# One matmul stream for A, router and W over y in three chunks of columns, and router scratch in PSUM

## The diff under test

A, router and W now lie in one tile of 1168 columns and are multiplied in three chunks of 390, 390 and 388 columns. The first goes to `ps_h` (A and router in columns 0 to 143, then 246 columns of W), the others to the two banks of `ps_f`, each with all eight steps before the next. The LoRA product of the first 246 columns overwrites `ps_h` from column 0; the x2 update is split into four. The exponentials and kept probabilities of the router move from SBUF to columns of `ps_h`, and the scaling by the inverse sum moves into the one-hot product, so one small operation goes.

```diff
--- before.py
+++ after.py
@@ -17,6 +17,7 @@
 ER = E * R
 NR = 2 * E - 1
 AR = ER + NR + 1
+W_CUTS = (246, 636)
 TOPK = int(2 * np.log(L))
 assert TOPK == 9
 LN_EPS, EPS, C_CLAMP, LORA_SCALE = 1e-5, 1e-6, 0.5, 2.0
@@ -121,8 +122,7 @@
         y = zr
         x1, x2 = sb("x1", [P, D]), sb("x2", [P, D])
         yh, yl = sb("ln_x1_t_hi", [P, KT, P], FR), sb("ln_x1_t_lo", [P, KT, P], FR)
-        wh, wl = sb("w_hi", [P, KT, D], FR), sb("w_lo", [P, KT, D], FR)
-        arh, arl = sb("ar_hi", [P, KT, AR], FR), sb("ar_lo", [P, KT, AR], FR)
+        arwh, arwl = sb("ar_w_hi", [P, KT, AR + D], FR), sb("ar_w_lo", [P, KT, AR + D], FR)
         bh, bl = sb("b_hi", [P, D], FR), sb("b_lo", [P, D], FR)
         gbias = sb("gbias", [P, D])
         rbb = sb("router_bias", [P, NR])
@@ -143,9 +143,8 @@
         lg, lg2 = sb("logits", [P, NR]), sb("logits_less_8", [P, NR])
         lm = sb("logits_top8", [P, 8])
         nlm = sb("neg_logit_max", [P, 1])
-        pe_, psum_ = sb("p_exp", [P, NR]), sb("p_sum", [P, 1])
+        psum_ = sb("p_sum", [P, 1])
         pinv = sb("p_inv", [P, 1])
-        pm = sb("p_kept", [P, NR])
         poh = sb("p_onehot", [P, E, NR])
         ewt = sb("expert_w", [P, E])
         hw = sb("h_w", [P, ER])
@@ -155,6 +154,7 @@
         ps_h = pb("ps_h", HALF)
         ps_a, ps_b = pb("ps_a", D), pb("ps_b", D)
         ps_t = pb("ps_t", HALF)
+        pe_, pm = ps_h[:, HALF - 4 * R:HALF - 4 * R + NR], ps_h[:, HALF - 2 * R:HALF - 2 * R + NR]
 
         consts_in, gates_in, small_in, gbias_in = sem("consts_in"), sem("gates_in"), sem("small_in"), sem("gbias_in")
         c_in, xq_in, xr_in = sem("c_in"), sem("xq_in"), sem("xr_in")
@@ -179,10 +179,15 @@
         dve_t, dve_y, dve_r = sem("dve_t"), sem("dve_y1"), sem("dve_r")
         pool_x, pool_y = sem("pool_x"), sem("pool_y1")
 
-        SPLITS = [(w_t[k], D, wh[:, k, :], wl[:, k, :]) for k in range(KT)]
+        EDGES = (0, AR + W_CUTS[0], AR + W_CUTS[1], AR + D)
+        W_OUT = (ps_h[:, AR:EDGES[1]], ps_f[:, 0:EDGES[2] - EDGES[1]], ps_f[:, HALF:HALF + EDGES[3] - EDGES[2]])
+        LORA_OUT = ps_h[:, 0:W_CUTS[0]]
+        W_COLS = (slice(0, W_CUTS[0]), slice(W_CUTS[0], W_CUTS[1]), slice(W_CUTS[1], D))
+
+        SPLITS = [(w_t[k], D, arwh[:, k, AR:AR + D], arwl[:, k, AR:AR + D]) for k in range(KT)]
         SPLITS += [(b_t, D, bh[:, :], bl[:, :])]
-        SPLITS += [(ar_t[:, 0:KT // 2, :], KT // 2 * AR, arh[:, 0:KT // 2, :], arl[:, 0:KT // 2, :]),
-                   (ar_t[:, KT // 2:KT, :], KT // 2 * AR, arh[:, KT // 2:KT, :], arl[:, KT // 2:KT, :])]
+        SPLITS += [(ar_t[:, 0:KT // 2, :], KT // 2 * AR, arwh[:, 0:KT // 2, 0:AR], arwl[:, 0:KT // 2, 0:AR]),
+                   (ar_t[:, KT // 2:KT, :], KT // 2 * AR, arwh[:, KT // 2:KT, 0:AR], arwl[:, KT // 2:KT, 0:AR])]
 
         STAGES = [zi, x1, x2, zr]
         SPLITS_AT = (4, 8)
@@ -270,7 +275,7 @@
                 sp.dma_start(vn[s][0:1, :], ks[0:1, :]).then_inc(vi_copied, 16)
 
             def store(b):
-                sp.wait_ge(x2_r, b + 1)
+                sp.wait_ge(x2_r, 4 * (b + 1))
                 sp.nop(nofuse=True)
                 sp.dma_start(x2_dram[b], x2[:, :]).then_inc(x2_out, 16)
 
@@ -424,7 +429,7 @@
 
             def router_exp(b):
                 act.wait_ge(lm_r, b + 1)
-                nc.scalar.activation(pe_[:, :], lg[:, :], ACT.Exp, bias=nlm[:, 0:1],
+                nc.scalar.activation(pe_, lg[:, :], ACT.Exp, bias=nlm[:, 0:1],
                                      accum_out=psum_[:, 0:1]).then_inc(pexp, 1)
 
             def corr_exp(b, h):
@@ -438,7 +443,7 @@
             def ht_out(b):
                 act.wait_ge(ht_mm, b + 1)
                 if over(b, 1):
-                    act.wait_ge(lora_mm, b)
+                    act.wait_ge(lora_mm, 3 * b)
                 nc.scalar.activation(hth[:, :], ps_t[:, 0:P], ACT.Copy).then_inc(ht_hi, 1)
 
             def vr_out(b, s):
@@ -536,7 +541,7 @@
 
         @block.vector
         def _(dve):
-            chy, cht, chr_ = Chain(dve, dve_y, 2), Chain(dve, dve_t, 7), Chain(dve, dve_r, 8)
+            chy, cht, chr_ = Chain(dve, dve_y, 2), Chain(dve, dve_t, 7), Chain(dve, dve_r, 7)
 
             def setup():
                 n = [0]
@@ -683,18 +688,16 @@
                 dve.wait_ge(pexp, b + 1)
                 chr_.add(nc.vector.reciprocal(pinv[:, :], psum_[:, :]))
 
-            def keep_probs():
-                chr_.wait()
-                chr_.add(nc.vector.tensor_scalar(pm[:, :], lg2[:, :], NEG_TEST, pinv[:, 0:1], ALU.is_lt, ALU.mult))
-
             def kept_probs():
                 chr_.wait()
-                chr_.add(nc.vector.tensor_tensor(pm[:, :], pm[:, :], pe_[:, :], ALU.mult))
+                chr_.add(nc.vector.scalar_tensor_tensor(pm, lg2[:, :], NEG_TEST, pe_,
+                                                        ALU.is_lt, ALU.mult))
 
             def probs_of_experts():
                 chr_.wait()
-                chr_.add(nc.vector.tensor_tensor(poh[:, :, :], onehot[:, :, :],
-                                                 pm[:, :].unsqueeze(1).to_broadcast([P, E, NR]), ALU.mult))
+                chr_.add(nc.vector.scalar_tensor_tensor(poh[:, :, :], onehot[:, :, :], pinv[:, 0:1],
+                                                        pm.unsqueeze(1).to_broadcast([P, E, NR]),
+                                                        ALU.mult, ALU.mult))
 
             def expert_weights():
                 chr_.wait()
@@ -715,11 +718,18 @@
                 nc.vector.tensor_tensor(htl[:, :], ps_t[:, 0:P], hth[:, :].bitcast(FP),
                                         ALU.subtract).then_inc(ht_lo, 1)
 
-            def x2_step(b):
-                dve.wait_ge(lora_mm, b + 1)
+            def x2_main_0(b):
+                dve.wait_ge(ar_mm, b + 1)
                 dve.wait_ge(x1b_r, b + 1)
-                nc.vector.scalar_tensor_tensor(x2[:, :], ps_f[:, :], tg[:, 1:2], x2[:, :],
+                nc.vector.scalar_tensor_tensor(x2[:, W_COLS[0]], W_OUT[0], tg[:, 1:2], x2[:, W_COLS[0]],
                                                ALU.mult, ALU.add).then_inc(x2_r, 1)
+
+            def x2_step(b, n):
+                dve.wait_ge(lora_mm, 3 * b + n + 1)
+                if n == 0:
+                    dve.wait_ge(x2_r, 4 * b + 1)
+                nc.vector.scalar_tensor_tensor(x2[:, W_COLS[n]], LORA_OUT if n == 0 else W_OUT[n], tg[:, 1:2],
+                                               x2[:, W_COLS[n]], ALU.mult, ALU.add).then_inc(x2_r, 1)
 
             def period(b, s):
                 if at(b, -2):
@@ -746,7 +756,6 @@
                     neg_max(b + 1, 1)
                 if has(b - 1):
                     inverse_exp_sum(b - 1)
-                    keep_probs()
                     kept_probs()
                     probs_of_experts()
                     expert_weights()
@@ -757,6 +766,7 @@
                     parts(b, s, 1)
                 if has(b - 1):
                     ht_low(b - 1)
+                    x2_main_0(b - 1)
                 if has(b + 1):
                     top_8(b + 1, 1)
                     less_8(0)
@@ -776,7 +786,9 @@
                     inverse_sums()
                     less_9(1)
                 if has(b - 1):
-                    x2_step(b - 1)
+                    x2_step(b - 1, 0)
+                    x2_step(b - 1, 1)
+                    x2_step(b - 1, 2)
                 if at(b, -2):
                     split_weights((0, SPLITS_AT[0]))
                 if at(b, -1):
@@ -852,44 +864,43 @@
             def transpose_y(b):
                 for h in range(2):
                     pe.wait_ge(y_r, 2 * b + h + 1)
-                    if over(b, 1) and h == 1:
-                        pe.wait_ge(ht_lo, b)
+                    if over(b, 1):
+                        if h == 0:
+                            pe.wait_ge(x2_r, 4 * (b - 1) + 2)
+                        else:
+                            pe.wait_ge(ht_lo, b)
                     for k in range(4):
                         ins = nc.tensor.transpose((ps_h, ps_t)[h][:, blk(k)], y[:, blk(4 * h + k)],
                                                   cst[:, IDENT - N_SPLIT, :])
                     ins.then_inc(yt_mm, 1)
 
-            def a_and_router(b):
-                pe.wait_ge(yt_lo, 2 * b + 1)
-                if not over(b, 1):
-                    pe.wait_ge(stage_lo, len(SPLITS))
-                for k in range(KT):
-                    if k == KT // 2:
+            def ar_and_w(b, n, ks):
+                if n == 0:
+                    pe.wait_ge(yt_lo, 2 * b + 1)
+                    if not over(b, 1):
+                        pe.wait_ge(stage_lo, len(SPLITS))
+                elif ks[0] == 0 and over(b, 1):
+                    pe.wait_ge(x2_r, 4 * (b - 1) + n + 2)
+                out = ps_h[:, 0:EDGES[1]] if n == 0 else W_OUT[n]
+                for k in ks:
+                    if n == 0 and k == KT // 2:
                         pe.wait_ge(yt_lo, 2 * b + 2)
```

(46 more changed lines are left out.)

## What the kernel has to compute

```python
def _L0_ffn_ref(x, base_W, base_b, router_W, router_b, A, B, expert_map):
    # x 16 x 128 x 1024; base_W 1024 x 1024; router_W 15 x 1024; A 8 x 16 x 1024; B 8 x 1024 x 16
    base_out = jnp.einsum('btd,od->bto', x, base_W) + base_b
    logits = jnp.einsum('btd,nd->btn', x, router_W) + router_b
    probs = jax.nn.softmax(logits, axis=-1)
    topk_p, topk_i = jax.lax.top_k(probs, E)
    mapped = expert_map[topk_i]
    onehot = (mapped[..., None] == jnp.arange(E)).astype(x.dtype)
    w = jnp.einsum('btk,btke->bte', topk_p, onehot)
    h = jnp.einsum('btd,erd->bter', x, A)
    lora = jnp.einsum('bter,eor->bto', h * w[..., None], B) * SCALING
    return base_out + lora
...
x = x + jnp.tanh(g_xattn[0]) * _L0_xattn_ref(_layernorm(x, axis=-1), ctx_4096, ctx_4096)
x = x + jnp.tanh(g_ffn[0]) * _L0_ffn_ref(_layernorm(x, axis=-1), L0_ffn_base_W, ...)
x = x + jnp.tanh(g_xattn[1]) * _L1_xattn_ref(ctx_4096, _layernorm(x, axis=-1), ctx_4096)
x = x + jnp.tanh(g_ffn[1]) * _L1_ffn_ref(_layernorm(x, axis=-1), L1_ffn_W, ...)
```

## Baseline

| what | value |
|---|---|
| median time, 3 runs | 1352.11 us |
| the profiled execution's own time, and its span | 1351.0 us, 1349.2 us |
| busy over the span: PE, DVE, ACT, POOL | 93%, 73%, 54%, 44% |
| 300.00 to 333.40 us (first half): busy us of PE, DVE, ACT, POOL | 33.40, 29.07, 20.19, 17.12 |
| the same stretch: granted TensorE clock | 1.00 |
| first matmul into `ps_h` of two successive batches | 300.41 us and 331.39 us |

### Its profile

How to read it: one execution, slowest core, us unless ns; L and a number is a source line. 1 busy time by engine, 2 the same in 40 slices (tenths; PEclk the granted TensorE clock), 3 DMA queues, 4 the chain that set the end, 5 groups by cost and what they waited for, 6 DMA issues and landing times.

```text
span 1349.2 us, 23351 instructions
## 1 busy us (share of the span) xinstructions
PE 1250.0 (93%) x7360; PEld 1086.9 (81%) x7360; DVE 981.4 (73%) x2243; ACT 726.8 (54%) x1449; POOL 598.7 (44%) x583
## 2 busy tenths in 40 slices
PE   3589999999999999577999999999999999999975
PEld 2467888888888877466999999999899999999965
DVE  2788888888888886278686668667876776677642
ACT  5755565665565532066665556555655665565521
POOL 3555555555555533243444345434543454345310
PEclk8699999999999999789999999999999999999997
DMA  6322333332222220332021101110111111111000
GB/s 239 110 71 87 98 90 103 118 105 86 86 86 86 86 55 34 135 98 95 17 63 48 47 31 62 47 47 31 62 46 42 36 62 34 46 45 63 1 16 32
DMA packets 42683, 92.64 MB, mean 69 GB/s; under 512 B 4752, under 2 KB 22288, under 8 KB 42640
## 3 DMA queue, kind: packets, MB, share of 16 engines
q1 hardware_dynamic: 42640, 92.11, 21.4%
HBM read 62.67 MB, written 16.78 MB: 59 GB/s over the span
## 4 chain that ended last, share of the span: by engine, by line
PE 40%; DVE 10%; issue 5%; ACT 2%; POOL 0%; DVEq 0%; DMA 0%; POOLq 0%; ACTq 0%
PE ps_t L1548 6%; PE ps_f L83 6%; PE ps_f L85 6%; PE ps_f L84 6%; PE ps_o L83 3%; PE ps_o L85 3%; PE ps_o L84 3%; DVE neg_row_max L1369 3%; PE ps_s L83 3%; PE ps_s L84 3%; PE ps_s L85 2%; DVE probs_t_lo L1383 2%; DVE bn L1335 1%; DVE x L1391 1%; DVE y_t_lo L1396 1%
## 5 line engine op out<-in xcount | busy, mean ns | idle before, releaser
L1142 POOL TENSOR_SCALAR probs<-probs,row_inv,tanh_gates 128x1024 f32<-128x1024 f32 x128 | 154.2, 1204 | 230.8 <-DVE row_inv L1376 224.9
L1230 ACT ACTIVATE probs_t_hi<-ps_t 128x512 fp32r<-128x512 f32 x256 | 138.8, 595 | 116.5 <-PE ps_t L1548 116.4
L1369 DVE TENSOR_REDUCE neg_row_max<-ps_s 128x1 f32<-128x1024 f32 x128 | 155.4, 1214 | 61.9 <-PE ps_s L85 61.7
L1221 ACT ACTIVATE probs<-ps_s,neg_row_max 128x1024 f32<-128x1024 f32 x128 | 143.5, 1121 | 61.2 <-DVE neg_row_max L1369 61.2
L1383 DVE TENSOR_TENSOR probs_t_lo<-ps_t,probs_t_hi 128x512 fp32r<-128x512 f32 x256 | 163.8, 681 | 9.8 <-ACT probs_t_hi L1230 9.7
L83 PE MATMUL ps_o<-probs_t_hi,v_t_lo 128*128 128x256 f32 x512 | 152.7, 298 | 5.7 <-DVE x L1391 5.7
L1548 PEld LDWEIGHTS ps_t<-ident,probs 128*128 128x128 f32 x1024 | 117.8, 141 | 42.2 <-POOL probs L1142 14.6
L1548 PE MATMUL ps_t<-ident,probs 128*128 128x128 f32 x1024 | 139.0, 277 | 13.5 <-DVE probs_t_lo L1383 5.8
L84 PE MATMUL ps_o<-probs_t_lo,v_t_hi 128*128 128x256 f32 x512 | 145.3, 284 | 0.0
L85 PE MATMUL ps_o<-probs_t_hi,v_t_hi 128*128 128x256 f32 x512 | 145.2, 284 | 0.0
L83 PE MATMUL ps_f<-a_w_hi,y_t_lo 128*128 128x384 f32 x384 | 134.4, 350 | 3.8 <-ACT ps_f L1264 1.7
(11 more groups left out here) (208 smaller groups left out, 3206.5 us busy)
## 6 DMA issues: line engine op xcount, KB each, us to landing
x_ln<-in_x SPq DMA_DIRECT2D x16, 512.0 KB, 3.3
ctx<-in_ctx SPq DMA_DIRECT2D x16, 512.0 KB, 4.2
x_res<-in_x SPq DMA_DIRECT2D x16, 512.0 KB, 4.4
x_dram<-x SPq DMA_DIRECT2D x16, 512.0 KB, 2.9
x2in<-x_dram SPq DMA_DIRECT2D x16, 512.0 KB, 3.2
ctx_stage<-in_ctx SPq DMA_DIRECT2D x16, 512.0 KB, 4.3
ctx_stage<-in_ctx_t SPq DMA_DIRECT2D x16, 512.0 KB, 3.7
out<-z SPq DMA_DIRECT2D x16, 512.0 KB, 2.7
```

The source lines that it names most:

```text
L1142: nc.gpsimd.tensor_scalar(pr[n % 2][:, :], pr[n % 2][:, :], rinv[:, n:n + 1], tg[:, 0:1], ALU.mult, ALU.mult).then_inc(prob_r, 1)
L1221: nc.scalar.activation(pr[n % 2][:, :], ps_s[n % 2][:, :], ACT.Exp, bias=nmx[:, n:n + 1], accum_out=rsum[:, n:n + 1]).then_inc(exp_r, 1)
L1230: nc.scalar.activation(pth[g % 2][:, 4 * h:4 * h + 4, (n % GT) * P:(n % GT + 1) * P], ps_t[h][:, :].rearrange("p (k t) -> p k t", t=P), AC ...
L1369: nc.vector.tensor_reduce(nmx[:, n:n + 1], ps_s[n % 2][:, :], AX.X, ALU.max, negate=True).then_inc(max_r, 1)
```

## A guess before measuring

The prediction took TensorE to bound the first half: a batch falls from 15.0 to 14.1 us, 0.9 us less, 14 us over 16 batches, giving 1338.5 us, with a range of 1333 to 1346 us.

## Timing with the edit

Change in run time: -1.0%.

The changed kernel takes 1338.95 us (median of 4 runs, 1337.81 to 1339.51) beside 1352.17 us before (4 runs). The ratio is 0.9898, with a 95% interval of 0.988 to 0.9916: 13.2 us faster.

What follows compares the result with a forecast made beforehand.

Steps and rivals of the forecast that it cites:

- TensorE as the bound of the first half: First half: TensorE, busy without a gap, sets the time of each 30.98 us period; 0.9 us less per batch.
- The cost of the new widths: TensorE matmuls: about 0.176 us each at 388 or 390 columns, 0.12 us at 246 columns, 14.1 us per batch.
- The predicted 14 us: First half: total saving over 16 batches, at 0.9 us per batch, from the 24 narrow matmuls.
- The later start of the router chain: VectorE: chain comes 1.6 us later, mostly absorbed as two small products fall from 1.22 and 1.32 to some 0.3 us.
- The transposes of y: TensorE: they wait for the first x2 piece; VectorE's queue must be through some 1 us earlier, expected to hold narrowly.
- The way to the other side: Router products stay slow in PSUM, transposes wait about 1.1 us every period, about 1356 us; slower overall had chance 0.04.

## Afterwards

### Why the prediction was right, and where a size was off

The main cause: TensorE sets the period of the first half, and the merge takes 24 narrow matmuls per batch out of it. Before, a batch paid 24 x 0.111 us for 144 columns and 54 x 0.228 us for 512 columns, 15.0 us. Now it pays 72 x 0.177 us over y and 6 x 0.178 us and 3 x 0.113 us over h, 14.15 us. That is 0.83 us less per batch and 13.3 us over 16 batches; the measured gain is 13.2 us, and from the first of these products to the start of the second half the trace is 13.5 us shorter (475.6 and 462.0 us). With the cuts moved so that the chunks are 152, 512 and 504 columns, and nothing else touched, the kernel took 1354.95 us instead of 1338.95 us; the kernel before took 1352.43 us beside it.

Point by point:

- TensorE as the bound of the first half, with 0.9 us less per batch: held. The period of the merged kernel is 30.04 us, 0.94 us less. That is 0.11 us more than the count of widths above. One part of it is the first 512-column matmuls behind the A and router product, 0.28 us from start to start before and 0.22 us now; where the rest lies is open. With VectorE's router products shortened and no merge, the kernel took 1353.27 us, no different from before within its interval, and VectorE only idled longer.
- The cost of the new widths, estimated at 0.176 us for 388 and 390 columns from 0.173 us at 384: measured 0.177 to 0.178 us. For 246 columns 0.12 us was put and 0.113 us measured (three start to start in 0.34 us, from 315.06 to 315.40 us). The predicted 14 us were 13.2 us, and the predicted 1338.5 us is within 0.5 us of the measured 1338.95 us.
- The later start of the router chain (the few small VectorE operations that turn the router's logits into expert weights), 1.6 us, absorbed because its small products get short with an operand in PSUM: held. The chain starts 8.34 us behind the first matmul of A and router instead of 6.76 us, and its products took 0.18 and 0.34 us instead of 1.22 and 1.32 us.
- The transposes of y, which now wait for the first piece of the x2 update, would be served some 1 us early: held, with 0.8 us.
- The way to the other side, a router chain that stays slow even in PSUM, priced at 1356 us with one wait of 1.1 us per period: the chain got short in PSUM, so this did not come about. With the router's scratch in SBUF and all else as after the change, where the chain is slow, the kernel took 1369.39 us: the direction was right and the size too small. What was wrong in that price is the durations and the number of waits. The chain's three small operations took 1.24, 2.33 and 0.28 us, 3.85 us in all, where they had taken 0.35, 1.22 and 1.32 us before the change, because they meet other GpSimd operations: before, the first of them started 0.32 us ahead of the end of GpSimd's addition to x, here it starts 1.28 us behind it. And TensorE waited in three places. From start to start the gaps in one period were 1.13 us before the transpose of h, 0.82 us before the transposes of y and 0.25 us before the next batch's transform (each less the 0.18 us of the matmul ahead of it). Together they are 2.2 us of the 2.4 us by which that period, 32.46 us, exceeds 30.04 us.

So the two parts of the change are not two gains. The merge is worth 13 us only with the router's scratch in PSUM; with it in SBUF the same merge costs 17 us against the kernel before (1369.39 beside 1352.43 us). The scratch in PSUM, with the one operation that it saves, is worth nothing without the merge (1353.27 us) and 30 us with it.

### What to carry to other kernels

When an engine runs without gaps, price a change by start-to-start times at each width, and look for matmuls whose width is below the point where the cost stops falling: columns that join such a matmul cost little, until it is some 240 wide. Above that the split did not matter in the two that were tried (256 + 456 + 456 columns took 1339.92 us, 390 + 390 + 388 columns 1338.95 us). Then ask what the longer first product delays: here a chain of tiny VectorE operations had to be freed from GpSimd first, or the same merge would have been a loss. Price such a chain with the neighbour that it will meet at its new time, not with the one that it meets now.

### What the runs showed of the hardware

The cost of an fp32r matmul with its weight load, at a granted clock of 1.00, start to start: 0.111 us at 144 columns, 0.112 at 152, 0.119 at 256, 0.173 at 384, 0.177 at 388, 0.208 at 456, 0.229 at 504, 0.228 at 512. From 256 to 512 columns that is 0.43 ns per column, close to one column per cycle at 2.4 GHz; a line through these meets 0.111 us at about 240 columns, and narrower matmuls came no lower in a row: with the first 8 columns of W in the first chunk, even the LoRA product's matmuls of 8 columns started 0.11 us apart (323.74, 323.85, 323.96 us). The Trainium skill, "TensorE: Matmul & The Clock Gate", section "LDWEIGHTS (loading the stationary operand)", gives the time of a weight load as its columns divided by 1.2, in ns; for the 128 columns here that is an estimate of 107 ns. Every matmul here has such a load, and the floor of 111 ns is 4 ns above the estimate. That the load is what stands behind the floor is likely by this, but was not tested by itself.

I had not expected how exactly small VectorE operations follow GpSimd. Before the change the two products, of 15 and 120 columns, were as long as the GpSimd operations beside them, for each of the first 13 batches (1.21 to 1.23 and 1.32 to 1.33 us); for the last three they took 0.17 to 0.18 and 0.28 us. Timelines of the kernel before, VectorE, with the same two operations in the last period, where GpSimd had nothing else to do at that time:

```profile
309.25 0.35 DVE L688 TENSOR_SCALAR p_kept<-logits_less,p_inv 128x15 f32<-128x15 f32 x1
...
310.89 1.32 DVE L696 TENSOR_TENSOR p_onehot<-onehot,p_kept 128x120 f32<-128x120 f32 x1
...
312.56 0.29 DVE L708 TENSOR_TENSOR h_w<-ps_h,expert_w 128x128 f32<-128x128 f32 x1
...
543.88 0.18 DVE L692 TENSOR_TENSOR p_kept<-p_kept,p_exp 128x15 f32<-128x15 f32 x1
544.09 0.28 DVE L696 TENSOR_TENSOR p_onehot<-onehot,p_kept 128x120 f32<-128x120 f32 x1
```

And GpSimd of the same kernel beside the first three of these rows:

```profile
307.18 2.39 POOL L319 TENSOR_TENSOR x<-x,gbias 128x1024 f32<-128x1024 f32 x1
309.52 1.31 POOL L327 TENSOR_TENSOR z_re<-z_re,k_cyc 128x512 f32<-128x512 f32 x1
310.77 1.30 POOL L329 TENSOR_TENSOR z_im<-z_im,k_cyc_swapped 128x512 f32<-128x512 f32 x1
312.03 2.43 POOL L323 TENSOR_TENSOR q_lo<-x_ln,q_hi 128x1024 fp32r<-128x1024 f32 x1
```

The product of 120 columns ends at 312.21 us, the GpSimd operation at 312.07 us; with GpSimd idle in the last period the same product takes 0.28 us. The Trainium skill, "SBUF — State Buffer", section "Who interferes with whom", says that a VectorE instruction with two SBUF inputs contends with a GpSimd instruction that reads SBUF, that the port pair which the two share is an exclusive lock, so that the one which comes second blocks until the other is done, and that a VectorE instruction with at most one SBUF input, outside the two-port modes, does not contend. The traces agree: with one input in PSUM the products took 0.18 and 0.34 us in all 16 batches, whatever GpSimd did. It is not the kind of operation: the product of `ps_h` with the expert weights is a TENSOR_TENSOR as well, has one input in PSUM, and took 0.29 us under GpSimd's operation of 2.43 us. The tensor_scalar of 15 columns, with one SBUF tensor as input, was held too where it met a GpSimd operation (1.24 us with the router's scratch in SBUF and the merge, 0.35 us before the change, where it ends 0.03 us behind the addition to x). The Trainium skill says in the same section that tensor_scalar can enter a two-port mode and can then contend with GpSimd; the lengths fit that, though no row shows in which mode it ran.
